# Two gated cross-attention layers with a routed expert stage: expert choice split in two, values and mixture moved, second attention's scores begun ahead of the projection, zero products on TensorE ahead of the first gathered rows

## Chip, cores and metric

The kernel runs on one core of a Trainium2 chip. The metric is the device time of one execution in microseconds. The profile names the engines PE (TensorE, matrix products), PEld (its weight loads), DVE (VectorE), ACT (ScalarE), POOL (GpSimd) and SP (SyncE, which issues most transfers).

## What is computed

Inputs are x (2 x 1024 tokens, width 256) and a context of 2 x 77 rows, with masks. Two layers follow, each a gated cross-attention (16 heads of 16) and a gated feed-forward part. Cut to what matters:

```python
# layer 0: attention with capped logits, then a sum of two of eight experts
u = q @ k.T * scale / sqrt(16);  logits = tanh(u) * exp(log_C)
attn = softmax(where(mask, -inf, logits));  x += tanh(g) * (attn @ v) @ W_out.T
probs = sigmoid(norm(x) @ router_w.T);  topw, sel = top_k(probs, 2)
h = square(relu(norm(x) @ W1[e]));  y = h @ W2[e]      # widths 256 x 4, 512 x 4
x += tanh(g) * sum_over_the_two(y * topw / sum(topw))
# layer 1: attention with projected keys, values and queries, then a low-rank part
kv = ctx @ W_kv + b_kv;  q = norm(x) @ W_q + b_q
x += tanh(g) * (softmax(masked(q @ k.T / 4)) @ v @ W_o + b_o)
x += tanh(g) * (gelu(norm(x) @ U1 @ V1 + b1) @ U2 @ V2 + b2)
```

## The kernel before, in words

The program is written out by hand: every engine has its own list of calls, and semaphores join them. An engine works through its list in order, so a wait in one call holds up every call behind it. The 2048 tokens are cut into BL = 4 blocks of 512 tokens (NT = 4 row tiles of 128 each), two blocks for each batch entry.

**First attention** (`attend0`, TensorE's list; the other engines have matching loops). For each block i and head half g: scores (`score_half`, which calls `quad` and `last_keys`), tanh and exponent on ScalarE, weighted values and sums (`weigh`), reciprocal of the sums on VectorE (`invert`), its spread over the heads (`spread`), the division (`normalise`), and the output product (`project`), which VectorE adds to x (`add`). Beside this run the layer's norm for the experts (`norm_moments`, POOL's `rsqrt`, `normalise_rows`, turned by `turn(1, i, k)`), the routing product (`route`), its exponent (`route_odds`, ScalarE), and the choice of two experts on VectorE: `choose_first` (the best expert, eight linked steps), `choose_second` (the next best, six), TensorE's `rank` (counts tokens ahead) and `place_tokens` (row numbers). "Linked" steps wait for each other by a semaphore. POOL's `scatter(i)` then writes the normalised rows to memory, sorted by expert, with eight indirect transfers.

**Experts.** There are TILES = 39 tiles of 128 sorted rows. SP loads rows into `xg` as soon as `scatter(0)` and `scatter(1)` have landed and the first table is there. For a tile j TensorE turns the rows (`turn_rows`, L927), multiplies (`first_product`, L948), turns the hidden values (`turn_hidden`, L964) and multiplies again (`second_product`, L977). VectorE's part of a tile is `square`, `rows_low_part`, `hidden_low`, and behind these three its list has one extra piece for each tile number j. Tile j + 2's first product needs the rows of VectorE's turn j - 1. Context values of the second layer (`prepare_values`, ScalarE's `widen`, VectorE's `layer1_values`) and keys (`prepare_keys`, `layer1_keys_high`, `layer1_keys_low`) come ahead of the tiles. From tile 23 on POOL gathers finished rows back (`gather(t)`, two indirect transfers for each row tile, into a ring of four), VectorE adds them to x (`mix(i, pair)`), and the norm of the next attention begins: `rsqrt(2, 0)` stands on POOL behind the first four gathers, and the gather of row tile 4 behind it.

**Second attention** (`attend1`). Its scores subtract the row maximum first. For block i + 1 the row scores (`row_scores`) and their maxima on VectorE (`row_max`, `whole_max`, `turn_max`) are worked out while block i is attended. `quad(1, i, g)` waits for the maxima, puts the mask (L565), three products of keys and queries (L571) and the subtracted maximum (L577) into four banks of the accumulator memory. A norm for the low-rank part (`norm_moments(3, i - 1)`, `normalise_rows(3, i - 1)`, `turn(3, i - 1, k)`, ScalarE's `turned_high_copy`, VectorE's `turned_low_part`) runs beside it. The low-rank part ends the program.

`keep_busy(bank, n)` issues n products of a tile of zeros into a bank that nobody reads. `turned_bank` says into which bank a turn goes: those in `LAST_TURNS` use a second one, so their two halves don't wait for each other.

## Time and profile before

| | us |
|---|---|
| median of 3 runs | 456.79 (456.04 to 456.82) |
| profiled execution | 459.37 |
| its span, first to last instruction | 457.5 |
| PE busy in it | 411.2 |
| DVE busy | 283.3 |
| ACT busy | 204.4 |
| POOL busy | 155.0 |

The profile is one execution, so durations are its own. "Busy" counts instructions at work, not how well they use the engine. A timeline row gives the start, the duration (of all instructions that it merges), the engine, the line, what is written from what, how many, and in brackets how long the engine had been idle and what released it. "issue" means that the profile shows no releaser. PEclk is the granted TensorE clock as a share of its upper level.

### The profile page before, as it was taken

Reading aid. Unit: us, or ns where it says so; the run is one execution under the profiler, and the core shown is the slowest. Engines: PE = TensorE matmul, PEld = TensorE weight load, DVE = VectorE, ACT = ScalarE, POOL = GpSimd, SP = SyncE. Lnnn points to the kernel's source line nnn. Section 1 sums busy time; section 2 is a strip of 40 time slices with the busy share of each in tenths; the row PEclk is TensorE's granted clock in tenths of the full one; section 3 lists DMA queues with packets and bytes.
Section 4 is the critical chain, followed back from the end, with each engine's and each line's share of the span. In section 5 each row is a group of like instructions: output and inputs, shape, how many; then the busy total and the mean of one; then the engine's idle time right before and its main releaser. Section 6 shows DMA issues by size and latency. Waiting matters only on the chain. (4 is left out here: it accounts for less than half of the span.)

```text
span 457.5 us, 9208 instructions
## 1 busy us (share of the span) xinstructions
PE 411.2 (90%) x3132; PEld 298.1 (65%) x3132; DVE 283.3 (62%) x722; ACT 204.4 (45%) x331; POOL 155.0 (34%) x214
## 2 busy tenths in 40 slices
PE   6999969886988999899977999998978998999995
PEld 6664737574966998798866878565635555554442
DVE  6569794987466467654665685287587764434322
ACT  2889797521334444344433433521431432345551
POOL 1616687485539200000634120483822301203000
PEclk9999999998599999999988999999999999999999
DMA  5797204023235222322524110521000000000012
GB/s 148 198 317 251 86 1 138 15 92 94 81 113 188 69 71 72 93 70 70 150 70 128 46 59 24 148 80 28 31 1 2 1 0 1 1 1 23 31 56 76
DMA packets 35936, 35.74 MB, mean 78 GB/s; under 512 B 8932, under 2 KB 33588, under 8 KB 35892
## 3 DMA queue, kind: packets, MB, share of 16 engines
q1 hardware_dynamic: 32388, 26.76, 19.3%
q0 software_dynamic: 3072, 8.39, 5.9%
q8 instruction: 28, 0.46, 0.5%
q14 instruction: 16, 0.13, 0.1%
q10 hardware_dynamic: 432, 0.00, 0.0%
HBM read 22.56 MB, written 12.58 MB: 77 GB/s over the span
## 5 line engine op out<-in xcount | busy, mean ns | idle before, releaser
L948 PE MATMUL bank<-big,xt 128*128 x234 | 65.6, 417 | 12.4 <-DVE xt L1785 8.9
L977 PE MATMUL bank<-big,ht 128*128 x468 | 66.7, 293 | 0.0
L977 PEld LDWEIGHTS bank<-big,ht 128*128 128x128 f32 x468 | 59.7, 194 | 0.0
L948 PEld LDWEIGHTS bank<-big,xt 128*128 128x128 f32 x234 | 42.9, 193 | 22.5 <-issue 15.4
L1792 DVE TENSOR_TENSOR ur<-bank,ur 128x512 f32<-128x512 f32 x39 | 26.8, 688 | 43.1 <-ACT ur L1243 43.1
L1243 ACT ACTIVATE ur<-bank 128x512 f32<-128x512 f32 x39 | 23.3, 598 | 64.9 <-PE bank L948 64.9
L1427 POOL DMA_INDIRECT rows_in<-xn,place_u x32 | 32.0, 1000 | 25.4 <-DVE place_u L1677 16.9
L1389 POOL TENSOR_TENSOR veps<-mv,eps_sb 128x4 f32<-128x4 f32 x16 | 4.1, 256 | 106.5 <-DVE mv L1561 91.8
L1434 POOL DMA_INDIRECT z_ring<-rows_out,back_u x16 | 15.4, 962 | 71.0 <-DMA rows_out<-yo 66.5
L665 PE MATMUL bank<-w_out_sb,at 128*128 128x256 f32 x128 | 30.3, 386 | 3.3 <-DVE at L1605 3.3
L1418 POOL TENSOR_TENSOR big<-unit_raw,big 128x256 fp32r<-128x256 f32 x40 | 28.0, 733 | 9.1 <-ACT big L1230 9.0
L1575 DVE TENSOR_SCALAR xn<-xs,mv,rstd 128x256 f32<-128x256 f32 x64 | 25.1, 454 | 8.1 <-issue 4.5
L665 PEld LDWEIGHTS bank<-w_out_sb,at 128*128 128x128 f32 x128 | 23.4, 190 | 8.1 <-DVE at L1605 4.6
L1255 ACT ACTIVATE yo<-bank 128x256 f32<-128x256 f32 x39 | 15.0, 385 | 30.1 <-PE bank L977 30.1
L1370 ACT ACTIVATE work<-bank,b_sb 128x512 f32<-128x512 f32 x32 | 20.3, 685 | 16.7 <-PE bank L1024 16.7
L1798 DVE TENSOR_TENSOR ht<-bank,ht 128x512 fp32r<-128x512 f32 x39 | 26.6, 682 | 1.7 <-ACT ht L1249 1.6
L1597 DVE RECIPROCAL inv_sb<-bank 128x128 f32<-128x128 f32 x16 | 15.3, 954 | 17.7 <-PE bank L639 17.6
L1434 POOL DMA_INDIRECT z_late<-rows_out,back_u x16 | 15.6, 976 | 28.7 <-DMA rows_out<-yo 24.4
L964 PE MATMUL bank<-cst,ur 128*128 128x128 f32 x156 | 25.2, 288 | 0.0
L1249 ACT ACTIVATE ht<-bank 128x512 fp32r<-128x512 f32 x39 | 23.6, 604 | 2.2 <-PE bank L964 2.1
L1172 ACT ACTIVATE work<-bank 128x2048 f32<-128x2048 f32 (+1 forms) x16 | 19.0, 1236 | 9.6 <-PE bank L577 9.2
L1166 ACT ACTIVATE work<-work,ebias,cap 128x2048 f32<-128x2048 f32 (+1 forms) x16 | 22.7, 1452 | 0.0
(283 smaller groups left out, 851.7 us busy)
## 6 DMA issues: line engine op xcount, KB each, us to landing
unit_raw<-in_w SPq DMA_DIRECT2D x24, 256.0 KB, 6.3
xg<-rows_in SPq DMA_DIRECT2D x39, 128.0 KB, 2.0
rows_out<-yo SPq DMA_DIRECT2D x39, 128.0 KB, 1.7
out<-xs SPq DMA_DIRECT2D x8, 256.0 KB, 2.1
xs<-in_x SPq DMA_DIRECT2D x3, 512.0 KB, 5.8
rows_in<-zeros SPq DMA_DIRECT2D x9, 128.0 KB, 5.3
mask_sb<-in_mask SPq DMA_DIRECT2D x1, 616.0 KB, 6.6
xs<-in_x SPq DMA_DIRECT2D x2, 256.0 KB, 2.8
```

Source lines behind the costliest of these rows:

```text
L665: ins = pe.matmul(tile_of(PRJ, t), at[:, g, t * P:(t + 1) * P], w[:, g, :], start=(g == 0), stop=(g == G - 1))
L948: ins = pe.matmul(bank[:, HID[j % 2], :].rearrange("p (n u) -> p n u", n=2), x_part[:, k, :], w, start=(k == term == 0), stop=(k == KE - 1 ...
L964: ins = pe.transpose(bank[:, HT, cs], ur[:, j % 2, cs], ident)
L977: ins = pe.matmul(bank[:, YT, 0:E], h_part[:, cs], w, start=(c == term == 0), stop=(c == 2 * UC - 1 and term == 2), skip_group_check=True)
L1243: nc.scalar.activation(ur[:, j % 2, :], bank[:, HID[j % 2], :], ACT.Relu).then_inc(rectified, 1)
L1249: nc.scalar.activation(ht[:, j % 2, 0, :], bank[:, HT, :], ACT.Copy).then_inc(high, 1)
L1418: nc.gpsimd.tensor_tensor(lo, raw, hi.bitcast(F32), ALU.subtract).then_inc(unit_low, 1)
L1427: nc.gpsimd.indirect_dma_start(xd, bass.IndirectOffsetOnAxis(place_u[:, c, at_tile:at_tile + 1], 0), xn[:, slot[1, i], t, :], None).then_i ...
L1434: nc.gpsimd.indirect_dma_start(z_of(t)[:, c, :], None, yd[0:(EARLY if t < NB * NT else TILES) * P, :], bass.IndirectOffsetOnAxis(back_u[:, ...
L1575: v.tensor_scalar(xn[:, slot[s, i], t, :], xs[:, i * NT + t, :], mv[:, t, 0:1], rstd[:, t:t + 1], ALU.subtract, ALU.mult).then_inc(xn_done, 1)
L1792: v.tensor_tensor(ur[:, j % 2, :], bank[:, HID[j % 2], :], ur[:, j % 2, :], ALU.mult).then_inc(squared, 1)
L1798: v.tensor_tensor(ht[:, j % 2, 1, :], bank[:, HT, :], ht[:, j % 2, 0, :].bitcast(F32), ALU.subtract).then_inc(low, 1)
```

## The change

In the first attention `choose_first` is cut into `choose_begin` (four steps) and `choose_rest` (four steps), and for blocks 0 and 1 other VectorE work goes between them; `rank(0)` moves behind `weigh(0, 2, 1)`. Ahead of the experts, VectorE's keys, moments, values and `place_tokens(2)` change places, ScalarE's `layer1_keys_high` goes ahead of `route_odds(2)`, `widen(1)` begins when half of the first values are done, and TensorE's `prepare_values(1)` moves ahead of the first `turn_rows`, with eight zero products behind it. Among the tiles, `mix`, the two norms and the turns of the second attention move by one or two tiles, and POOL's `rsqrt(2, 0)` moves behind the gathers of row tiles 4 and 5. In the second attention `quad` is cut into `quad_keys` (mask and keys) and `quad_max` (the maximum); the next block's `quad_keys` goes ahead of `project`, and the norm's turn and rows move.

```diff
-LAST_TURNS = ((1, BL - 2), (1, BL - 1), (2, 1))
+LAST_TURNS = ((1, BL - 2), (1, BL - 1), (2, 0), (2, 1))
...
+                elif (s, i, k) == (2, 0, 1):
+                    pe.wait_ge(kv_copied, 6)
...
             def quad(a, i, g):
-
+                quad_keys(a, i, g)
+                quad_max(a, i, g)
+
+            def quad_keys(a, i, g):
+
+                if i >= BL:
+                    return
                 b, n = i // NB, NC * (G * i + g)
                 if n:
                     pe.wait_ge(capped if a == 0 else prob[1], 2 * (G * i + g) - 1)
                 if a == 1:
-                    pe.wait_ge(max_ready, i + 1)
+                    pe.wait_ge(q_low, min(G * (i + 1) + g, G * BL))
                     pe.wait_ge(rowmax, PAIRS * min(G * (i + 1) + g, G * BL))
...
+                if a == 0:
+                    ins.then_inc(scored[0], 1)
+
+            def quad_max(a, i, g):
+
                 if a == 1:
+                    pe.wait_ge(max_ready, i + 1)
...
-                ins.then_inc(scored[a], 1)
+                    ins.then_inc(scored[1], 1)
...
             def prepare_values(b):
...
-                pe.wait_ge(keys_split, 2 * (b + 1))
...
+                    pe.wait_ge(keys_split, 2 * b + part + 1)
...
+                    if part == b == 0:
+                        ins.then_inc(values_begun, 1)
...
+                    weigh(0, i, 1)
                     rank(i - 2)
-                    weigh(0, i, 1)
...
             def attend1():
...
-                    quad(1, i, 0)
+                    if i == 0:
+                        quad_keys(1, 0, 0)
+                    quad_max(1, i, 0)
...
+                    if i + 1 == BL:
+                        turn(3, i - 1, 0)
+                        last_keys(1, i, 1)
+                        turn(3, i - 1, 1)
+                        return
+                    last_keys(1, i, 1)
                     turn(3, i - 1, 0)
-                    last_keys(1, i, 1)
-                    turn(3, i - 1, 1)
-                    if i + 1 == BL:
-                        return
...
                     row_scores(i + 1, 1)
+                    turn(3, i - 1, 1)
                     weigh(1, i, 1)
                     turn_max(i + 1)
                     spread(1, i, 1)
+                    quad_keys(1, i + 1, 0)
                     project(1, i)
...
             attend0()
...
+            prepare_values(1)
+            keep_busy(QUAD[2], 8)
             turn_rows(0)
             rank(BL - 2)
-            prepare_values(1)
             turn_rows(1)
...
-                elif j == TILES - 11:
+                elif j == TILES - 10:
                     turn(2, 0, 0)
-                elif j == TILES - 10:
                     turn(2, 0, 1)
...
             def widen(b):
...
-                    act.wait_ge(kv_done, B + b)
+                    act.wait_ge(values_begun, 1)
...
+                if b:
+                    act.wait_ge(kv_done, B + b)
...
+            layer1_keys_high()
             route_odds(BL - 2)
-            layer1_keys_high()
             widen(1)
...
+                exponent(1, G * i + 1, 0)
                 turned_high_copy(3, i - 1, 0)
-                exponent(1, G * i + 1, 0)
                 exponent(1, G * i + 1, 1)
...
-            rsqrt(2, 0)
             for t in range(RING, NB * NT):
+                if t == RING + 2:
+                    rsqrt(2, 0)
...
-            choose_first(0)
+            choose_begin(0)
             invert(0, 2, 0)
+            choose_rest(0)
+            normalise(0, 2, 0)
             choose_second(0)
-            normalise(0, 2, 0)
+            normalise_rows(1, 1)
             place_tokens(0)
-            normalise_rows(1, 1)
             invert(0, 2, 1)
...
-            choose_first(1)
+            choose_begin(1)
             add(0, 2, range(NT // 2, NT))
+            choose_rest(1)
...
             normalise(0, 3, 1)
+            layer1_keys_low()
             plan_first_table()
             choose_first(BL - 2)
-            add(0, BL - 1, range(0, NT // 2))
+            add(0, BL - 1)
             choose_second(BL - 2)
-            add(0, BL - 1, range(NT // 2, NT))
-            layer1_keys_low()
+            norm_moments(1, BL - 1)
             layer1_values(0)
             rows_low_part(0)
-            norm_moments(1, BL - 1)
+            place_tokens(BL - 2)
+            layer1_values(1)
             rows_low_part(1)
-            layer1_values(1)
-            place_tokens(BL - 2)
+            normalise_rows(1, BL - 1)
             square(0)
-            normalise_rows(1, BL - 1)
             square(1)
...
                     mix(0, 0)
-                elif j == TILES - 13:
+                elif j == TILES - 12:
                     mix(0, 1)
-                elif j == TILES - 12:
+                elif j == TILES - 11:
                     norm_moments(2, 0)
                     normalise_rows(2, 0)
-                elif j == TILES - 11:
+                elif j == TILES - 10:
                     turned_low_part(2, 0, 0)
-                    mix(1, 0)
-                elif j == TILES - 10:
                     turned_low_part(2, 0, 1)
                 elif j == TILES - 9:
                     queries_low(0, 0)
-                    mix(1, 1)
+                    mix(1, 0)
                 elif j == TILES - 8:
                     queries_low(0, 1)
-                    norm_moments(2, 1)
+                    mix(1, 1)
                 elif j == TILES - 7:
                     first_row_max(0, 0)
-                    normalise_rows(2, 1)
+                    norm_moments(2, 1)
                 elif j == TILES - 6:
                     first_row_max(0, 1)
+                    normalise_rows(2, 1)
...
                 invert(1, i, 0)
-                normalise_rows(3, i - 1)
+                if i + 1 == BL:
+                    normalise_rows(3, i - 1)
                 row_max(i + 1, 0)
                 queries_low(i + 1, 1)
                 normalise(1, i, 0)
+                if i + 1 < BL:
+                    normalise_rows(3, i - 1)
+                if i == 1:
+                    mix(3, 0)
                 turned_low_part(3, i - 1, 0)
                 if i == 1:
-                    mix(3, 0)
                     mix(3, 1)
                 turned_low_part(3, i - 1, 1)
```

## Rows read from the trace of the kernel before

**Rows 1.** page, part 1: busy us (share of the span) xinstructions of each engine.

```profile
PE 411.2 (90%) x3132; PEld 298.1 (65%) x3132; DVE 283.3 (62%) x722; ACT 204.4 (45%) x331; POOL 155.0 (34%) x214
```

**Rows 2.** stretches from:to, length, busy (xinstructions) by engine, PEclk, DMA share, GB/s.

```profile
61.19:69.86 8.67, 5.24 (x26) 2.16 (x26) 8.15 (x23) 6.53 (x6) 6.93 (x10) 0.84 0.00 0
...
67.00:70.50 3.50, 3.50 (x10) 0.50 (x2) 2.66 (x12) 0.72 (x2) 1.54 (x3) 0.51 0.00 0
...
94.52:114.08 19.56, 13.94 (x68) 10.98 (x67) 16.05 (x61) 3.71 (x11) 12.71 (x17) 0.91 0.29 91
...
101.40:104.90 3.50, 0.00 (x0) 0.00 (x0) 3.38 (x10) 0.68 (x2) 3.50 (x6) 0.96 0.14 37
...
104.90:108.00 3.10, 3.09 (x13) 2.50 (x14) 1.92 (x8) 0.38 (x1) 0.88 (x2) 0.50 0.36 108
...
114.80:125.00 10.20, 10.20 (x44) 9.51 (x43) 4.17 (x16) 3.73 (x8) 5.75 (x6) 0.50 0.26 91
...
332.00:334.00 2.00, 0.01 (x1) 0.00 (x0) 2.00 (x5) 0.00 (x0) 2.00 (x4) 1.00 0.00 0
```

**Rows 3.** timeline, 60 to 91 us: start, us, engine, line, operation [idle before <-releaser].

```profile
64.28 1.16 PE L650 MATMUL bank<-inv_sb,cst 128*128 128x128 f32 x8 [2.24 <-DVE inv_sb L1597]
...
66.63 0.19 PE L911 MATMUL bank<-chosen_b,tri 128*128 128x40 bf16 x1 [1.19 <-DVE chosen_b L1655]
...
71.91 0.96 DVE L1597 RECIPROCAL inv_sb<-bank 128x128 f32<-128x128 f32 x1 [2.05 <-PE bank L639]
...
90.37 1.04 POOL L1427 DMA_INDIRECT rows_in<-xn,place_u  x1 [3.07 <-DVE place_u L1677]
```

**Rows 4.** timeline, 94 to 127 us: PE around the first gathered rows.

```profile
94.27 1.85 PE L894 MATMUL bank<-rt_raw,xr 128*128 128x8 f32 x16
...
104.91 0.69 PE L927 MATMUL bank<-cst,xg 128*128 128x128 f32 x2 [3.51 <-DMA xg<-rows_in]
...
114.14 1.35 PE L548 MATMUL bank<-cst,xn 128*128 128x128 f32 x8 [2.17 <-DVE xn L1575]
...
116.56 3.42 PE L894 MATMUL bank<-rt_raw,xr 128*128 128x8 f32 x16
...
119.83 2.91 PE L948 MATMUL bank<-big,xt 128*128 x6
...
126.95 1.65 PE L948 MATMUL bank<-big,xt 128*128 x6 [0.87 <-issue]
```

**Rows 5.** timeline, 304 us: four zero products (two passes each) of the second attention.

```profile
304.06 1.16 PE L502 MATMUL bank<-zeros 128*128 128x128 f32 x8
```

**Rows 6.** timeline, 224 to 254 us: expert tiles while the first rows are mixed.

```profile
223.98 1.58 PE L948 MATMUL bank<-big,xt 128*128 x6
...
227.47 1.68 PE L948 MATMUL bank<-big,xt 128*128 x6
...
231.07 1.40 DVE L1810 SCALAR_TENSOR_TENSOR xs<-z_ring,gw,xs 128x256 f32<-128x256 f32 x3 [2.76 <-DMA z_ring<-rows_out,back_u]
...
237.33 1.02 POOL L1434 DMA_INDIRECT z_ring<-rows_out,back_u  x1 [0.19 <-issue]
...
246.84 2.01 PE L948 MATMUL bank<-big,xt 128*128 x6 [2.35 <-DVE xt L1785]
...
253.40 1.55 PE L948 MATMUL bank<-big,xt 128*128 x6
```

**Rows 7.** timeline, 313 to 374 us: second attention.

```profile
313.90 3.72 PE L665 MATMUL bank<-w_out_sb,at 128*128 128x256 f32 x16 [0.78 <-DVE at L1605]
...
334.05 0.37 PE L565 MATMUL bank<-mbT,rows_of_key 64*128 64x512 bf16 x1 [2.04 <-DVE mx L1825]
...
341.19 0.68 DVE L1586 TENSOR_TENSOR first_x<-bank,first_x 128x512 fp32r<-128x512 f32 x1
...
354.98 0.63 PE L548 MATMUL bank<-cst,xn 128*128 128x128 f32 x4 [0.26 <-DVE xs L1616]
...
373.73 2.48 DVE L1825 TENSOR_REDUCE mx<-bank 128x8 f32<-128x512 f32 x4 [0.56 <-PE bank L868]
```

More of the change, by code:

```diff
@@ L299, in flamingo @@
         chain = sem("chain")
-        kv_done, kv_copied = sem("kv_done"), sem("kv_copied")
+        kv_done, kv_copied, values_begun = sem("kv_done"), sem("kv_copied"), sem("values_begun")
         unit_loaded = [sem(f"unit_loaded{u}") for u in range(UNITS)]
@@ L1333, in _ @@
                 take(j)
-                if j == TILES - 11:
+                if j == TILES - 10:
                     turned_high_copy(2, 0, 0)
-                elif j == TILES - 10:
                     turned_high_copy(2, 0, 1)
@@ L1630, in unit_low_part, with choose_begin @@
                                 ALU.subtract).then_inc(unit_low_here, 1)
-            def choose_first(i):
+            def choose_begin(i):
                 tiles, (odd, p, key, w, one1, one2), (m1, k1, m2, k2), wide, lowest = per_block(i)
@@ L1639, in choose_first, with choose_rest @@
                 link(v.tensor_tensor(key, p, wide(m1), ALU.is_equal))
+            def choose_rest(i):
+                tiles, (odd, p, key, w, one1, one2), (m1, k1, m2, k2), wide, lowest = per_block(i)
                 link(v.tensor_tensor(key, key, lowest, ALU.mult))
@@ L1643, in choose_first @@
                 link(v.scalar_tensor_tensor(out=w, in0=one1, scalar=-4.0, in1=p, op0=ALU.mult, op1=ALU.add))
+            def choose_first(i):
+                choose_begin(i)
+                choose_rest(i)
             def choose_second(i):
@@ L2049, in _ @@
                     mix(0, 0)
-                elif j == TILES - 13:
+                elif j == TILES - 12:
                     mix(0, 1)
-                elif j == TILES - 12:
+                elif j == TILES - 11:
                     norm_moments(2, 0)
                     normalise_rows(2, 0)
-                elif j == TILES - 11:
+                elif j == TILES - 10:
                     turned_low_part(2, 0, 0)
-                    mix(1, 0)
-                elif j == TILES - 10:
                     turned_low_part(2, 0, 1)
```

## The prediction

> **What bounds the kernel now.** I read the page first: TensorE is busy for 90% of the span, VectorE for 62% [rows 1]. The end is set by TensorE wherever it runs without holes, so I then looked, with the table of stretches and the timeline, for TensorE's holes and for stretches at the lower of its two clock levels. A granted clock of 1.00 is the 2.4 GHz level, 0.50 the 1.2 GHz level. There are three places that the change touches.
>
> Place A, 60 to 127 us. TensorE waits 2.24 us for a reciprocal that stands on VectorE behind eight linked steps of the expert choice, then 1.19 us for the second half of that choice, with a product of the attention queued behind the wait [rows 3]. Then the clock is at 0.51 for 3.5 us [rows 2]. At 104.91 TensorE has waited 3.51 us for the first gathered rows, at 114.14 another 2.17 us for normalised rows [rows 4]; the clock is at 0.50 in 104.9 to 108.0 and in 114.8 to 125.0 [rows 2].
>
> Place B, 224 to 254 us. A tile of the expert loop takes 227.47 - 223.98 = 3.49 us when nothing disturbs it; the next four tiles take 253.40 - 227.47 = 25.93 us [rows 6]. VectorE waits 2.76 us there for gathered rows, and POOL begins the gathers of row tiles 4 and 5 only at 237.33, behind the `rsqrt(2, 0)` that waits for VectorE's moments [rows 6].
>
> Place C, 287 to 400 us, the second attention. TensorE waits 0.78 us for the last `normalise` ahead of each projection, and in block 1 2.04 us for row maxima [rows 7].
>
> **Place A, the choice and rank(0).** From 61.19 to 69.86 VectorE is busy 8.15 of 8.67 us [rows 2]; the change puts the same operations in another order, with `invert(0, 2, 0)` at the head. So that block of work still ends near 69.9, but `spread(0, 2, 0)` can start near 62.2 instead of 64.28, `weigh(0, 2, 1)` no longer stands behind `rank(0)`, and TensorE reaches the sums that `invert(0, 2, 1)` needs before VectorE does. The 2.05 us that VectorE waited for them at 71.91 [rows 3] go. One more piece comes from TensorE's order: `spread(0, 2, 1)` now finds TensorE free when the reciprocal ends, about 0.9 us of queue; together 2.9 us. Further on, half of `choose_first(1)` moves behind the second half of `add(0, 2)`, which lets the sums of the next block start earlier, but VectorE does the same total; I count 0 for it (bounds 0 and 0.9 us) and take 2.85 us for the start of `scatter(1)`, now 90.37 [rows 3], so 87.5. POOL must have ended `scatter(0)`: eight descriptors and a split unit after 69.9, near 83, so POOL is free. What is late next is VectorE.
>
> **Place A, keys, values and first rows.** From 94.52 to 114.08 (`normalise(0, 3, 1)` to `normalise_rows(1, 3)`) VectorE is busy 16.05 of 19.56 us, idle 3.51 [rows 2]. The change fills the idle time: `layer1_keys_low` goes before the table (its product and ScalarE's copy, now put ahead of `route_odds`, are ready then), the moments and the first values stand where VectorE waited for the gathered rows, and `normalise_rows(1, 3)` comes before `square(0)`. Some 61 linked operations keep a hole of about 0.02 us each, so I take 2.3 of the 3.51 us (bounds 0 and 3.5). `prepare_values(1)` now runs without the 3.51 us wait before it; splitting `widen` costs no operation, one semaphore step only, at nothing: ScalarE is idle for 2.82 of the 3.5 us at 101.4 [rows 2], and if that cover went it would be below 0.1 us.
>
> The eight zero products: four cost 1.16 us [rows 5], eight 2.3 us at most. They lie between the values' end (near 100.4) and the first rows (scatter 2.85 us earlier, so near 102.1 instead of 104.9 [rows 4]); they overrun the rows by up to 0.6 us, which is hidden because VectorE reaches `rows_low_part(0)` only near 104. Without that cover they cost 0.6 us, and 2.3 us if rows were waiting already.
>
> The clock. At 1.2 GHz eight transposes took 1.35 us, sixteen small routing products 3.42 us (1.85 us at 94.27, at 2.4 GHz), a first product 2.91 us (1.65 us at 126.95) [rows 4]. From 114.14 to 119.83 there lie 5.69 us; at the full clock I work out 1.1 + 1.0 (rows and hidden transposes) + 1.85 = 3.95, so 1.7 us, and 1.25 us for the first product behind it: 2.95 us if TensorE stays at the upper level, 0 if it falls as before. Both holes of 3.5 and 2.2 us are gone in the new order, two of about 1 to 2 us stay; I take 2.95. Place A: 2.85 + 2.3 + 2.95 = 8.1 us (bounds 2.9 and 10.5).
>
> Here a rule speaks against the change. The Trainium skill, "TensorE: Matmul & The Clock Gate" (Part 1: The HAM clock gate), says that the monitor's count runs freely and doesn't restart with the kernel, so where it throttles varies from run to run. The trace agrees so far: a hole of 2.0 us at 332.0 left the clock at 1.00, one of 2.1 us at 112 was followed by 0.50 [rows 2]. By the rows alone the place gives 8.1 us; by that rule the holes that stay can still cost a fall, and the place gives 5.2.
>
> **Place B.** Undisturbed, four tiles are 4 x 3.49 = 13.96 us, with two turns (1.2 us) and one query product (1.5 us) 16.7 us; 25.93 - 16.7 = 9.2 us are lost. Three edits act together. `mix(0, 1)` one tile later: its last row tile lands at 231.07 [rows 6], when VectorE would get there, so the 2.76 us wait goes. `rsqrt(2, 0)` behind gathers 4 and 5: four indirect transfers issue from about 228.3, some 5 us with 1.02 us each [rows 6] and a gap, done by 233.4, before VectorE has the moments near 236.5; so the rsqrt isn't late, and the mixes of tile 4 and 5, two tiles later too, find their rows (TensorE's 2.35 us wait at 246.84 [rows 6] goes, and the lower clock with it). What stays: the norm itself holds VectorE for about 4.8 us, POOL's rsqrt between, and TensorE waits about 1.6 us for its rows. `turn(2, 0, 1)` in another bank beside `turn(2, 0, 0)` saves a tile of delay and costs no work. The second norm moves by one tile beside two row maxima; VectorE had 1.4 us to spare there, I count 0.5 us lost. So 9.2 - 1.6 - 0.5 = 7.1 us (bounds 3.5 and 9.2).
>
> **Place C.** `quad_keys` ahead of `project` fills the 0.78 us hole, in three blocks: 0 to 2.3 us. But in blocks 0 and 1 the next thing TensorE needs is VectorE's `add` behind a norm (at 354.98 it waits for it [rows 7]), so there it gives 0. It also delays the projection by some 0.6 us. Behind its new waits only `project(1, i)` stands; the row maxima they want are done by then. The other edit: `normalise_rows(3, i - 1)` behind `row_max(i + 1, 0)` removes the 2.04 us wait at 334.05 [rows 7]. But `turn(3, i - 1, 1)` is now issued behind `row_scores(i + 1, 1)`, while VectorE's order keeps `turned_low_part(3, i - 1, 1)` ahead of `row_max(i + 1, 1)`: VectorE must wait for scores, turn and ScalarE's copy. In block 1 that subtraction, 341.19 now, would end near 341.3, so of the gain of 2 us 0.4 are left. In block 2 the maxima start at 373.73, right after the scores [rows 7]; in the new order scores end near 373.3, the rest scores 0.7 later, turn 0.65, copy 0.6, subtraction 0.7: 375.9, so 2.15 us late, and invert, spread and projection with it; the early scores give back 0.7. Sum: 0.4 gained, 1.45 lost, so 1.0 us lost (bounds 2.3 gained, 4.3 lost).
>
> **The sum.** 8.1 + 7.1 - 1.0 = 14.2 us. The profiled execution took 459.37 us (its span 457.5), 2.6 us more than the median of 456.79; 459.37 - 14.2 = 445.2, and on the median's scale 442.6 us.
>
> **Rivals.**
> 1. The clock falls once or twice more in place A, or a hole of 2 us at 378 in block 2 makes it fall in C. For it: the holes left and [rows 2]; against: the zero products fill the largest. Price 2.95 in A, 1.7 in C: 445.6 to 447.3.
> 2. The mixes only move their wait: the gathers land when the queue lets them, and the norm's hole grows with the mixes behind it. For it: rows at 231.07 land with no time to spare; against: gathers 4 and 5 come 9 us earlier. Place B then gives 3.5: 446.2.
> 3. Slower: the second attention becomes VectorE's, at the one point `turned_low_part(3, i - 1, 1)` ahead of `row_max(i + 1, 1)`. In blocks 1 and 2 each TensorE hole of 2.15 us would bring a stretch at the lower clock, 1.7 us each: 7.7 us lost. It decides the sign once A and B together give less than 7.7, say 2.9 + 3.5: 456.79 + 1.3 = 458.1. Against it: the waits of A and B stand on rows, and block 1 has a gain to set against it.
> 4. The zero products don't do what the change says, the clock behind them is 0.50 as before, and they only cost time: A gives 8.1 - 2.95 - 0.6 = 4.6, 446.1.
>
> **Numbers.** Forecast 442.6 us: 0.52, its own range 438 to 445.5. Rival 1: 0.18, rival 2: 0.12, rival 4: 0.08; rival 3: 0.03; a mix of these that ends within 0.2% of before (0.9 us, about what a measurement of this kernel can tell from no change): 0.03; the rest, 0.04, is that C gains as much as its holes allow, near 439. The range runs from 437.5 to 450.0, which takes in rivals 1, 2 and 4 and two of them together. Faster 0.94, same 0.03, slower 0.03.
>
> **What would show it.** Right: TensorE's wait for the first gathered rows below 1 us and the clock at 1.00 behind it; the first product of tile 2 near 113 instead of 119.8; the four tiles from the 28th on in some 18 to 19 us instead of 25.9, with no wait for z rows on VectorE; in block 2 of the second attention VectorE idle before `row_max` for over 2 us. Wrong: a clock of 0.50 between 100 and 125 us for over 3.5 us, POOL late with `rsqrt(2, 0)`, or a second attention that is shorter than before by more than 1 us.

## The result, and the profile after

The changed kernel takes 450.16 us (median of 4 runs, 449.50 to 451.51) against 456.42 us (4 runs of the kernel before beside it, 454.61 to 456.82): ratio 0.9874, 95% interval 0.9837 to 0.9912, so 5.8 us less by the ratio. I had forecast 14.2 us less and a range of 437.5 to 450.0. The sign is right, the size is not. Here and below the ratios leave out executions more than 1.5% above the fastest of the same kernel; the profiled ones of A alone (456.12 us) and of C alone (463.68 us) in experiment 1 are among them.

The profiled execution took 450.67 us, its span is 448.9 us: 8.6 us less than the profiled span of before (457.5). Busy times are nearly those of before [rows 1]: the change moves work, it doesn't remove any.

```profile
span 448.9 us, 9241 instructions
PE 406.9 (91%) x3148; PEld 293.9 (65%) x3148; DVE 283.1 (63%) x722; ACT 204.4 (46%) x331; POOL 155.3 (35%) x214
```

**Place A after.** TensorE's rows from 101 to 123 us, then VectorE's two rows ahead of the first gathered rows' low part:

```profile
101.38 0.24 PE L935 MATMUL bank<-chosen_b,ones 128*128 128x32 bf16 x4
104.25 0.41 PE L949 MATMUL bank<-cst,xg 128*128 128x128 f32 x2 [2.64 <-DVE xt L1817]
105.99 4.61 PE L970 MATMUL bank<-big,xt 128*128 x12 [1.33 <-issue]
110.43 1.04 PE L550 MATMUL bank<-cst,xn 128*128 128x128 f32 x8
112.26 1.95 PE L916 MATMUL bank<-rt_raw,xr 128*128 128x8 f32 x16
114.07 1.65 PE L970 MATMUL bank<-big,xt 128*128 x6
120.01 2.92 PE L970 MATMUL bank<-big,xt 128*128 x6 [1.31 <-issue]
```

```profile
102.92 0.39 DVE L1932 TENSOR_TENSOR vd<-bank,bv_rows 128x256 f32<-128x256 f32 x1
103.35 0.42 DVE L1933 TENSOR_TENSOR vd<-bank,bv_rows 104x256 f32<-104x256 f32 x1
103.69 0.41 DVE L1817 TENSOR_TENSOR xt<-bank,xt 128x256 fp32r<-128x256 f32 x1
```

The two long waits of [rows 4] are gone (3.51 us for the first rows, 2.17 us for the normalised rows), and two others stand there: 2.64 us for the low part of the first rows (L1817), which VectorE now does behind the moments and the first values, and 1.33 us ahead of the first product. The first product of tile 2 starts at 114.07 instead of 119.83 (forecast: near 113), the routing products take 1.95 us instead of 3.42. But the clock falls twice all the same, once behind those two waits and once behind the 1.31 us at 120.01. The table of stretches (busy time per engine and instructions, then PEclk, DMA share, GB/s); the first row is the stretch in which [rows 2] has 0.51:

```profile
67.00:70.50 3.50, 2.48 (x20) 1.43 (x20) 3.29 (x13) 3.11 (x4) 0.68 (x2) 1.00 0.10 14
101.60:104.20 2.60, 0.02 (x1) 0.00 (x0) 2.53 (x12) 0.21 (x1) 1.31 (x3) 1.00 0.38 104
106.00:110.00 4.00, 4.00 (x11) 3.19 (x12) 2.48 (x7) 0.60 (x1) 3.08 (x4) 0.57 0.24 84
119.00:124.00 5.00, 3.99 (x16) 3.31 (x16) 0.70 (x2) 1.03 (x3) 0.00 (x0) 0.66 0.19 56
332.00:334.00 2.00, 0.23 (x11) 0.00 (x0) 1.83 (x6) 0.00 (x0) 0.00 (x0) 1.00 0.04 8
334.00:338.00 4.00, 3.45 (x16) 2.34 (x16) 1.83 (x4) 0.60 (x1) 0.00 (x0) 0.61 0.01 2
369.00:373.00 4.00, 3.72 (x20) 2.83 (x24) 1.78 (x3) 0.60 (x1) 0.00 (x0) 0.57 0.00 0
```

**Place B after.** No wait for z rows is left, the clock is 1.00 throughout; what stays is the norm (TensorE waits 1.53 us for its rows) and half a microsecond ahead of some tiles. The rows answer to [rows 6]; the mixture is VectorE's, `rsqrt` POOL's:

```profile
226.90 1.79 DVE L1842 SCALAR_TENSOR_TENSOR xs<-z_ring,gw,xs 128x256 f32<-128x256 f32 x4
227.30 1.66 PE L970 MATMUL bank<-big,xt 128*128 x6 [0.51 <-issue]
233.05 0.20 POOL L1412 TENSOR_TENSOR veps<-mv,eps_sb 128x4 f32<-128x4 f32 x1 [5.99 <-DVE mv L1585]
236.04 1.09 PE L550 MATMUL bank<-cst,xn 128*128 128x128 f32 x8 [1.53 <-DVE xn L1599]
237.68 1.66 PE L970 MATMUL bank<-big,xt 128*128 x6 [0.54 <-issue]
```

**Place C after.** In blocks 1 and 2 VectorE waits for the second turn ahead of the row maxima (3.41 us in block 2; in block 1 0.59 us, behind a mixture), TensorE then waits 2.14 us for the maxima, and right behind that wait the clock is 0.50: eight spreading products take 2.04 to 2.08 us instead of 1.16 (the time at 1.00, in the rows of experiment 4).

```profile
334.37 0.69 PE L902 MATMUL bank<-cst,mxs 128*128 128x128 f32 x4 [2.14 <-DVE mxs L1898]
335.24 2.08 PE L664 MATMUL bank<-inv_sb,cst 128*128 128x128 f32 x8 [0.18 <-DVE inv_sb L1621]
...
364.52 0.69 DVE L1610 TENSOR_TENSOR late_x<-bank,late_x 128x512 fp32r<-128x512 f32 x1 [3.41 <-ACT late_x L1164]
365.13 2.48 DVE L1857 TENSOR_REDUCE mx<-bank 128x8 f32<-128x512 f32 x4
369.28 1.11 PE L902 MATMUL bank<-cst,mxs 128*128 128x128 f32 x4 [2.14 <-DVE mxs L1898]
370.19 2.04 PE L664 MATMUL bank<-inv_sb,cst 128*128 128x128 f32 x8
```

**The 8.6 us by place.** I read the start of the same work in both timelines and subtract:

| work | before | after | ahead by | so the place gave |
|---|---|---|---|---|
| first product, seven tiles ahead of the first query | 217.01 | 212.13 | 4.88 | A: 4.9 |
| first query product | 252.00 | 241.24 | 10.76 | B: 5.9 |
| maxima product, block 0 | 288.80 | 277.94 | 10.86 | 0.1 |
| maxima product, block 3 | 385.76 | 377.36 | 8.40 | C: -2.5 |
| end of the span | 457.5 | 448.9 | 8.6 | 0.2 |

My terms were 8.1, 7.1 and -1.0. The table is of one pair of executions and of places in the program, not of hunks of the change: what an execution loses to the lower clock is in it too, and that differs between executions of one order (experiments 1 and 6).

### The profile page after: what moved, and what is told of

Same layout as the page of the kernel before. It is cut to its first block and busy times, and to the rows that moved or that the text cites. A ratio compares the mean times of both kernels' runs of the same rounds, so it can differ in the third digit from the quotient of the medians.

```text
span 448.9 us, 9241 instructions
## 1 busy us (share of the span) xinstructions
PE 406.9 (91%) x3148; PEld 293.9 (65%) x3148; DVE 283.1 (63%) x722; ACT 204.4 (46%) x331; POOL 155.3 (35%) x214
## 5 line engine op out<-in xcount | busy, mean ns | idle before, releaser
L999 PE MATMUL bank<-big,ht 128*128 x468 | 64.9, 288 | 0.0
L999 PEld LDWEIGHTS bank<-big,ht 128*128 128x128 f32 x468 | 57.8, 189 | 0.0
L970 PEld LDWEIGHTS bank<-big,xt 128*128 128x128 f32 x234 | 43.8, 196 | 20.7 <-issue 13.4
L550 PE MATMUL bank<-cst,xn 128*128 128x128 f32 x120 | 18.3, 279 | 5.7 <-DVE xn L1599 3.0
L986 PE MATMUL bank<-cst,ur 128*128 128x128 f32 x156 | 23.5, 273 | 0.0
```

The costliest lines, as they stand in the source:

```text
L970: ins = pe.matmul(bank[:, HID[j % 2], :].rearrange("p (n u) -> p n u", n=2), x_part[:, k, :], w, start=(k == term == 0), stop=(k == KE - 1 ...
L986: ins = pe.transpose(bank[:, HT, cs], ur[:, j % 2, cs], ident)
L999: ins = pe.matmul(bank[:, YT, 0:E], h_part[:, cs], w, start=(c == term == 0), stop=(c == 2 * UC - 1 and term == 2), skip_group_check=True)
```

## Experiments

Ratios are to the kernel before, run beside each kernel, with 95% intervals. Its runs there have a median of 455.1 to 456.6 us.

**1. The places one by one.** Hunks of the change alone: A (values, zero products, `widen`, choice, VectorE's order to tile 2), B (mixture, `rsqrt`, turn), C (`quad_keys`, order of `attend1`).

```
a_alone:  + prepare_values(1); keep_busy(QUAD[2], 8)  + choose_begin/choose_rest ...
b_alone:  + elif j == TILES - 12: mix(0, 1) ...  + if t == RING + 2: rsqrt(2, 0)
c_alone:  + quad_keys(1, i + 1, 0)  + row_scores(i + 1, 1); turn(3, i - 1, 1) ...
ab:       the hunks of a_alone and b_alone
```

> Only place A's edits (choice split, values and zero products moved, widening split) on the kernel before. Theory 1, the places add up and the profiled pair shows each rightly: the tile that starts at 217.01 before and at 212.13 after gives place A 4.9 us, so about 451.7 us against 456.6. Theory 2, the profiled run of before lost about 2.5 us to stretches at the lower clock that its other runs do not lose, and they lie in place A: 2.4 us, about 454.2. My prediction had 8.1 us, 448.5.

> Only place B's edits (mixes, rsqrt and the turn of the first block moved by a tile or two). From the two traces the place gives 10.8 - 4.9 = 5.9 us: 450.7 us. If the gain is only a wait that the earlier first rows of place A have shortened, under 3 us: 453.6 or more. My prediction had 7.1 us, 449.5. In both cases VectorE should not wait for z rows and the clock should stay at 1.00 from 215 to 260 us.

> Only place C's edits (keys' half of the scores ahead of the projection, the row scores ahead of the second turn, the norm behind the first maxima). Theory 1, VectorE waits for the second turn ahead of the row maxima, TensorE for the maxima and the clock falls behind that wait in blocks 1 and 2: 2.1 us lost, 458.7 us, with two waits of about 2.1 us at the transposes of the maxima and two stretches at 0.50 behind them. Rival, the loss in the traces comes from what places A and B hand on, and C itself is neutral or gains its 0.7: 455.9 to 456.6. My prediction had 1.0 us lost, 457.6.

> The changed kernel with the second attention (place C) as it was before, so places A and B alone. If the timed gains of A and B alone multiply (0.9919 x 0.9913): 448.7 us of 456.3. If C's 2.5 us, as the stages' starts show them, are lost in every run of the changed kernel: 447.7, below the changed kernel's 450.2; if they are not, no less than 450.

Measured: A 0.9919 (0.9883 to 0.9956), B 0.9913 (0.9882 to 0.9944), C 1.0027 (0.9998 to 1.0056), A with B 0.9855 (0.9812 to 0.9898). In microseconds of 456: A -3.7, B -4.0, C +1.2, A with B -6.6 where the product says -7.6. So the places add up within their intervals, and in the timed runs the middle values of A and B are below what the two timelines show (4.9 and 5.9): B's interval, 2.6 to 5.4 us, leaves 5.9 out, A's, 2.0 to 5.3 us, takes 4.9 in. A with B took 449.3 us, between the two times that were expected, and can't be told from the changed kernel (0.9855 against 0.9874). C alone shows what it shows in the whole change: waits of 2.13 us for the maxima and 0.50 behind them in both blocks.

The start times within C tell more. From the maxima product of block 0 to that of block 3 it takes 96.96 us before (96.94 in its second profile), 97.02 with A alone, 99.61 with C alone, 99.42 in the changed kernel. But it takes 98.02 us with B alone and 98.25 with A and B, though both have place C as it was: behind the old wait for the maxima in block 1, which left the clock at 1.00 in the kernel before ([rows 2], [rows 7]), the clock falls there. TensorE of A with B, and one stretch of it (length, PE busy, PEclk, DMA share, GB/s):

```profile
320.27 0.37 PE L567 MATMUL bank<-mbT,rows_of_key 64*128 64x512 bf16 x1 [2.09 <-DVE mx L1839]
322.00:323.00 1.00, 1.00 (x10) 0.50 0.00 0
```

So beside A and B, C costs 99.42 - 98.25 = 1.2 us in these profiles; the 2.5 us of the table are its cost against an execution whose clock didn't fall there. Nor does the new wait always bring a fall: in after_kept (experiment 6), with the changed kernel's place C, the clock falls behind the 2.14 us in block 1 and stays at 1.00 behind the 2.13 us in block 2, and the stretch takes 98.38 us.

**2. Without the zero products.**

```diff
-            keep_busy(QUAD[2], 8)
             turn_rows(0)
```

> The changed kernel without the eight zero products in place A. If they do nothing (the clock falls at 106 us with and without them, since the hole lies behind them): within 0.5 us of the changed kernel, 449.7 to 450.7, and the wait for the first rows' low part longer by up to 2 us on TensorE. If they keep the clock up in what follows: a longer stretch at 0.50, 451.5 to 453. If they are in the way of the first rows: 448.

450.54 us, ratio 0.9883 (0.9852 to 0.9914): no difference that can be told from the changed kernel. In the profile the lower clock begins near 103 us and lasts to 110, in the changed kernel from 106 to 110, yet the fifth tile's first product starts at 126.23 against 126.24. Whether the zero products shorten the stretch at 0.50 is not shown: A alone has them, and there it lasts from 104 to 110.

**3. The order in place A.** rows_first changes VectorE alone, rows_zero also moves the zero products.

```diff
-            norm_moments(1, BL - 1)
-            layer1_values(0)
             rows_low_part(0)
+            norm_moments(1, BL - 1)
+            layer1_values(0)
```

```diff
-            keep_busy(QUAD[2], 8)
             turn_rows(0)
             rank(BL - 2)
             turn_rows(1)
+            keep_busy(HID[0], 8)
```

> The changed kernel with only VectorE's order changed (low part of the first rows ahead of the moments and values); the zero products stay ahead of the first rows. If the late low part alone made the clock fall at 106 us: clock 1.00 from 100 to 112 us and the fifth tile near 124.7, as with the zero products behind the second rows. If the wait of 1.33 us ahead of the first product is a register load that has nothing queued in front of it: that wait stays, with the zero products behind the rows it goes; the fifth tile between 125 and 126.

> The changed kernel with VectorE taking the low part of the first gathered rows ahead of the third norm's moments and the first values, and the eight zero products behind the second pair of rows instead of ahead of the first. Theory, place A lost its clock gain to two waits that the new order itself makes (2.64 us for that low part, 1.33 us ahead of the first product, both in front of the stretch at 0.50 from 106 us): both waits below 1 us, the clock at 1.00 from 100 to 112 us, the eight transposes of the last norm at 108.6 instead of 110.43, and 1.8 to 3 us less in all, 447.2 to 448.4 against 450.2. Rival, the clock falls there whatever TensorE does before, or VectorE sets the end of the place: within 0.5 us of the changed kernel.

rows_first: 450.17 us, 0.9856 (0.9810 to 0.9902); rows_zero: 449.90 us, 0.9875 (0.9844 to 0.9907). TensorE of rows_zero, and two of its stretches:

```profile
102.17 0.44 PE L949 MATMUL bank<-cst,xg 128*128 128x128 f32 x2 [1.72 <-DMA xg<-rows_in]
103.63 0.41 PE L949 MATMUL bank<-cst,xg 128*128 128x128 f32 x2 [0.76 <-DVE xt L1817]
103.88 1.95 PE L502 MATMUL bank<-zeros 128*128 128x128 f32 x16
105.59 1.64 PE L970 MATMUL bank<-big,xt 128*128 x6
108.64 1.66 PE L970 MATMUL bank<-big,xt 128*128 x6 [1.42 <-DVE xt L1817]
```

```profile
105.00:113.00 8.00, 6.44 (x44) 5.30 (x42) 6.53 (x24) 2.94 (x6) 5.36 (x7) 1.00 0.36 115
234.00:239.00 5.00, 4.31 (x19) 3.39 (x17) 2.29 (x5) 1.96 (x4) 2.04 (x3) 0.66 0.39 123
```

The wait for the low part is 0.76 us instead of 2.64, the 1.33 us ahead of the first product are gone where zero products are queued in front of it (in rows_first they stay, and the clock falls), and the clock is 1.00 to the fifth tile, which starts at 124.72 instead of 126.24 (123.42 in the kernel of experiment 5). So the mechanism is as expected in this profile and in that of `both` (experiment 5), where the clock is 1.00 from 98 to 128 us as well. It is no guarantee: in `best` (experiment 5 too), with the zero products in the same place behind waits of 1.78 and 0.83 us (here 1.72 and 0.76), the clock falls at 103 us and the zero products take 3.46 us instead of 1.95. The median doesn't show the gain here; in this execution the clock falls at 235 us, where the changed kernel's did not.

**4. The maxima.** keep_max fills the wait, max_ahead removes it.

```diff
+                elif i:
+                    xT_ready(3, i - 2)
+                    keep_busy(max_bank(i), 6)
+                pe.wait_ge(split_max, 2 * (i + 1))
```

```diff
+                row_max(i + 1, 1)
                 turned_low_part(3, i - 1, 1)
                 if i + 1 == BL:
                     break
-                row_max(i + 1, 1)
                 whole_max(i + 1)
                 invert(1, i, 1)
+                if i == 1:
+                    mix(3, 1)
```

> The changed kernel with six zero products ahead of the transposes of the maxima in blocks 1 and 2, so the wait of 2.14 us for the maxima stays as it is and TensorE is busy in it. If the clock behind the wait is a large part of place C's loss: no 0.50 in 318 to 386 us and 2 x 1.7 = 3.4 us less, 446.8. If TensorE's rate there is not what bounds the block (VectorE and ScalarE do): within 0.7 us of the changed kernel.

> The changed kernel with VectorE's row maxima of the second half ahead of the second turn's low part, and block 1's last mixture behind the reciprocal. Theory, the maxima are late because VectorE waits 3.41 us (block 2) for that turn: they start some 2.5 us earlier, TensorE's wait at the transposes of the maxima falls from 2.14 to under 0.5 us in both blocks, the clock stays at 1.00 behind it, and the gain is 2 x (1.85 + 1.7) = 7.1 us at most, 3.5 us if the clock's share is given back elsewhere: 443 to 446.7. Rival, the time goes to the next wait (the normalised sums ahead of the projection, the add behind it): 449.5 or more.

keep_max: 449.92 us, 0.9872 (0.9843 to 0.9900). TensorE of it, block 1: the maxima are as late as in the changed kernel, but the products behind them run at the upper level.

```profile
332.51 1.60 PE L502 MATMUL bank<-zeros 128*128 128x128 f32 x12
334.72 0.66 PE L903 MATMUL bank<-cst,mxs 128*128 128x128 f32 x4 [0.60 <-DVE mxs L1899]
335.58 1.16 PE L664 MATMUL bank<-inv_sb,cst 128*128 128x128 f32 x8 [0.21 <-DVE inv_sb L1622]
```

Block 0 to block 3 takes 97.47 us, so of C's 2.5 us in the profile the two falls of the clock are 99.42 - 97.47 = 1.95 and the late maxima themselves 0.5. The median moves by 0.2 us only, so what these falls cost in the timed runs is not shown.

max_ahead: 446.66 us, 0.9810 (0.9773 to 0.9847), 3.5 us less than the changed kernel by the medians, 2.9 by the ratios (the intervals just meet). VectorE, then TensorE, block 2:

```profile
360.86 2.48 DVE L1857 TENSOR_REDUCE mx<-bank 128x8 f32<-128x512 f32 x4 [1.54 <-PE bank L890]
363.76 0.68 DVE L1610 TENSOR_TENSOR late_x<-bank,late_x 128x512 fp32r<-128x512 f32 x1
...
365.41 0.66 PE L902 MATMUL bank<-cst,mxs 128*128 128x128 f32 x4
366.43 1.16 PE L664 MATMUL bank<-inv_sb,cst 128*128 128x128 f32 x8 [0.36 <-DVE inv_sb L1621]
```

The maxima begin with the scores, TensorE's wait for them is gone in both blocks, and block 0 to block 3 takes 93.90 us: 5.5 less than the changed kernel and 3.1 less than before. With VectorE's order made to fit, place C's new order is a gain in the profile; in the timed runs max_ahead (0.9810) is 2 us below A with B (0.9855), with intervals that overlap.

**5. Both orders, and one step more.** `both` is rows_zero with max_ahead. `best` adds two edits of place A:

```diff
+            rows_low_part(1)
             place_tokens(BL - 2)
             layer1_values(1)
-            rows_low_part(1)
...
                 if j == 0:
+                    load(3)
                     rank(BL - 1)
```

> The two orders together (first rows' low part first and the zero products behind the second rows; row maxima ahead of the second turn's low part, last mixture behind the reciprocal). If they act at places of their own, their gains add: 1.8 to 3 and 3.5 to 7, so 440 to 445 us against 450.2. If one only moves the other's lower clock to another place, no more than the better of the two.

> The kernel of the two orders together, and beside it: the registers of tile 3 loaded ahead of the last rank, and the second rows' low part ahead of the placing. If the 1.39 us ahead of the first product of tile 3 are that load and the 1.41 us ahead of the first product of tile 1 are VectorE's order, both go to under 0.5 us and the fourth tile starts 1 to 2.5 us sooner: 441.5 to 443 us against 443.8. If VectorE sets the tiles behind it, the start of the sixth tile doesn't move and the time is 443.8 within 0.6.

both: 443.84 us, 0.9735 (0.9703 to 0.9767); best: 441.56 us, 0.9683 (0.9634 to 0.9732). Both beat the changed kernel and the kernel before beyond their intervals. By the ratios the two orders bring 6.3 us together, where one by one they brought 0 and 2.9; both also lies clear of rows_zero and max_ahead, which ran beside it. In its profile the clock doesn't fall before 438 us. Whether best beats both is not settled: the intervals overlap, and the fifth tile starts at 123.58 us in best and at 123.42 in both. The 1.39 us ahead of tile 3's first product are gone in best, so they were the load of its registers, but in its profile the clock fell at 103 and at 113 us and took them back, and behind them the fifth tile waits 1.22 us for VectorE in best as in both.

**6. How much of the lower clock do ordinary runs have?** The kernel before profiled again; and both kernels with zero products put into place A's waits, nothing else moved.

```diff
 before_kept:
+            keep_busy(QUAD[2], 14)
             turn_rows(0)
...
             first_product(1)
+            keep_busy(YT, 9)
 after_kept:
             rank(BL - 2)
+            keep_busy(HID[0], 10)
             turn_rows(1)
+            keep_busy(HID[0], 5)
...
                     rank(BL - 1)
+                    keep_busy(LAST_KEYS, 6)
```

> The kernel before once more, for a second profile. If the stretches at 0.50 belong to the waits of the program, they lie at 67, 104, 114, 234 and 248 us again. If only some do and others come by chance, the profiled run of before (459.37 us, 2.6 us over its median) had more of them than most runs, and this one has at least one fewer and takes about 456 to 457 us.

> The kernel before with zero products in place A's two waits on TensorE (fourteen ahead of the first gathered rows, nine ahead of the last norm's transposes), nothing else moved. In its profile the clock should stay at 1.00 from 104 to 126 us and the first product of tile 2 should start near 117 instead of 119.83. If ordinary runs lose the same 2.95 us to the lower clock there as the profiled run does: 453.3 us against 456.2. If they lose much less, and the profiled run of before stands over its median for that reason: the profiled time falls by about 3 us and the median by under 1.

> The changed kernel with zero products in the waits that its own order makes in place A (ten ahead of the second rows, five ahead of the first product, six ahead of the first product of tile 3), nothing else moved. The clock should stay at 1.00 from 100 to 125 us. If the two stretches at 0.50 there cost what the rows show (first products of 3.26 to 4.6 us for 12 instead of some 3.2, 2.92 instead of 1.65): 2 to 3 us less, 447.4 to 448.2 against 450.2. If the time behind them is set by VectorE, or ordinary runs do not have them: within 0.7 us of the changed kernel.

before_again took 460.63 us in its profiled execution, where 455.1 is the median of the runs beside it. Of the two expectations the first holds: the clock falls at the same five places, at the first of them for longer (64 to 71 us instead of 67 to 70). Three of them:

```profile
114.00:126.00 12.00, 10.96 (x49) 10.27 (x50) 5.87 (x20) 3.73 (x8) 6.98 (x8) 0.57 0.25 88
234.00:239.00 5.00, 4.39 (x18) 3.85 (x19) 3.47 (x14) 1.47 (x3) 1.85 (x3) 0.66 0.10 30
248.00:253.00 5.00, 5.00 (x23) 4.49 (x24) 2.77 (x5) 1.47 (x3) 0.17 (x1) 0.66 0.25 75
```

Yet the places don't belong to the program alone. B alone has place A of the kernel before, and TensorE's wait for the first gathered rows is as long (3.51 us in [rows 4]), but in its profile the clock stays at 1.00 for 18 us behind it:

```profile
106.59 0.44 PE L929 MATMUL bank<-cst,xg 128*128 128x128 f32 x2 [3.56 <-DMA xg<-rows_in]
104.00:124.00 20.00, 13.47 (x88) 10.88 (x88) 15.11 (x53) 5.76 (x13) 12.40 (x16) 1.00 0.33 107
```

before_kept holds the clock from 104 to 123 us (it falls at 124, behind a wait of 1.34 us), tile 2's product starts at 118.06 instead of 119.83 and 120.73. The last two rows are its first product seven tiles ahead of the first query and that query's product:

```profile
102.27 3.29 PE L502 MATMUL bank<-zeros 128*128 128x128 f32 x28
112.47 2.17 PE L502 MATMUL bank<-zeros 128*128 128x128 f32 x18
118.06 1.64 PE L948 MATMUL bank<-big,xt 128*128 x6
...
216.15 1.58 PE L948 MATMUL bank<-big,xt 128*128 x6
...
247.18 0.39 PE L495 MATMUL bank<-first_x,wq 128*128 128x512 f32 x1
```

Its profiled execution took 455.44 us, 4 to 5 us less than the two of before, but its ratio is 0.9971 (0.9938 to 1.0003): 1.3 us. Little of the 4 to 5 us lies in place A: at 216.15 it is 0.9 us ahead of before (217.01), at the first query 4.8 (252.00). In between is place B, where nothing was changed; its seven tiles take 31.03 us here, 34.99 and 35.61 in the two profiles of before. In this execution the clock doesn't fall there, and VectorE doesn't wait for the rows of the second mixture. after_kept: 448.95 us, 0.9826 (0.9784 to 0.9869), 1.2 us less than the changed kernel by medians, 2.2 by ratios; the intervals overlap, so its two theories are not told apart. Its clock is 1.00 from 98 to 114 us and then falls to 118, though TensorE had waited no longer than 0.3 us since 102. Each execution's mean granted clock goes along with its time. Over 65 executions of the kernel before in four groups of runs it lies between 0.964 and 0.987, the median is 0.979; the two profiled ones had 0.972 and 0.968. The 7 executions at 0.972 or less have a median of 458.1 us, the 24 at 0.983 or more 455.3.

## Why the prediction was wrong

**Place A, keys, values and first rows: right on VectorE, wrong on TensorE.** `scatter(1)` starts at 86.44 (forecast 87.5; 1 us better. The clock did not fall at 67 us, which I had not counted: it falls near there in the five profiles with the old order of place A, in none of the eleven with the new one). VectorE ends the last norm's rows at 107.91 instead of 114.08: 6.2 us sooner, 3.9 from the part ahead and the 2.3 that I had taken. The step that failed is the one on the clock: "Both holes of 3.5 and 2.2 us are gone in the new order, two of about 1 to 2 us stay; I take 2.95." The paragraph before it had written that VectorE reaches `rows_low_part(0)` only near 104 us, and counted that as cover for the zero products. It is a hole for TensorE: the second rows need the first rows' low part, so TensorE stands from 101.6 to 104.25, and the zero products lie ahead of that hole, not in it. A second hole I had not seen at all: the register load of the first product, hidden before behind the 3.17 us of the values' second half, which the change moved away; it shows as 1.33 us. In all six profiles with this order (the changed kernel, A alone, A with B, no_zeros, keep_max, max_ahead) the clock falls behind these waits, between 102 and 111 us; behind the 1.31 us at 120 it falls in five of them, not in A with B. Place A gave 4.9 of 8.1 in the profile. Where the order was mended, the fifth tile starts 7.2 to 8.5 us sooner than before (131.90 against 124.72 and 123.42), so the 8.1 was there to be had. Rival 1, the clock falling again in place A, is what came, and its price of 2.95 us is about what was missing (3.2).

By the rule of the Trainium skill that I had weighed, "TensorE: Matmul & The Clock Gate" (Part 1: The HAM clock gate), the place would have given 5.2; the profile shows 4.9. The rule's other half, that the place of a fall varies from run to run, agrees with the 3.51 and 3.56 us for the same rows, one followed by 0.50 and one not; the count itself is in no row here.

**Place B: right in kind, 1.2 us too large.** The waits for z rows are gone, `rsqrt` waits for VectorE and isn't late, the norm's wait is 1.53 us (forecast 1.6). The seven tiles up to the first query take 29.1 us instead of 35.0, 5.9 less instead of 7.1. The rest is ahead of tiles: 0.29, 0.51 and 0.54 us that the profile puts to "issue", where I had 0.5 in all. But the 9.2 us that I read as lost were those of one execution: before_kept's loses some 4 us less in the same order, without the falls at 234 and 248 us, and timed alone B brings 4.0 us (2.6 to 5.4).

**Place C: the mechanism to the point, the clock left out.** That `row_scores` ahead of the turn makes the maxima late is in the text ("375.9, so 2.15 us late"); VectorE waits 3.41 us and TensorE 2.14, in block 1 too, where I had counted the gain as larger than the loss. By the table C cost 2.5 us, 1.95 of them the two falls of the clock that stood in rival 3 at 1.7 each, and not in my sum. Of the 2.5, A and B without C lose 1.3 to a fall of their own (98.25 against 96.96 us). Beside them C costs 1.2 us, by the timed runs of C alone 1.2 as well (interval -0.1 to 2.6), so near the forecast of 1.0, but in part by luck: my parts were late maxima without a fall. max_ahead shows that the one point named in rival 3 was the cause: with the maxima ahead of that low part, C gains.

**The scale.** "459.37 - 14.2 = 445.2, and on the median's scale 442.6" carried the whole sum of one execution over to the median. That execution ran at a mean clock of 0.972, and much of what I counted in A and B was time at 0.50 in it. Other executions don't lose all of that: before_kept's place B takes 4.0 us less than before's in the same order, and B alone's place A runs at 1.00 from 104 to 124 us, where before's was at 0.50 for some 13 us. Profile to profile the change brought 8.7 us, by medians 6.3: some 2.4 us of the miss are this. The account of this pair: 3.2 in A, 1.2 in B, 1.2 in C (2.5 less 1.0, less the 0.3 of the two small rows) and 2.4 of scale are 8.0 us; 14.2 - 6.3 = 7.9 was missing. The share of A is that of one execution: at the product of the table's first row, A with B is 7.7 us ahead of before (209.28 against 217.01) and A alone 3.2 (213.80).

Left open: where in the unprofiled executions the clock falls (only their mean is known), what decides that a wait is followed by a fall, and why the profiled ones of before lie so low. The 0.8 us that the changed kernel loses between the fifth tile (5.7 ahead) and 212 us (4.9 ahead) need no cause of their own: that stretch takes 85.1 us in the profile of before, 85.9 in the changed kernel's, and between 84.3 and 87.1 in all sixteen profiles.

## What to carry to other kernels

When a wait is removed, follow each engine past it: work moved into another engine's idle time stands in front of something there, and what it delays is the next wait (a low part behind moments, maxima behind a low part). Filler that is to hold the clock belongs into the hole that is left, so find that hole in the new order first (in two of the three profiles with the zero products there the clock held). And before a term read from one profiled execution goes to the median, compare that execution's mean clock with the other runs', and profile the same order again: time at the lower clock is partly its own.

## What was not expected of the hardware

The mean granted clock of one unchanged program differed from 0.964 to 0.987 between executions, with 2.7 us between the medians of its two ends (458.1 and 455.3 us). One and the same wait is followed by a fall in one execution and not in another (3.51 and 3.56 us in place A, 2.04 and 2.09 in place C). And the load of two registers ahead of a product costs TensorE 1.31 to 1.39 us in the changed kernel, rows_zero and both when nothing is queued in front of it (1.08 where the rows before it ran at 0.50, 1.53 in B alone), none or 0.29 us with zero products there (rows of after_kept):

```profile
102.00 2.48 PE L502 MATMUL bank<-zeros 128*128 128x128 f32 x20
105.02 1.28 PE L502 MATMUL bank<-zeros 128*128 128x128 f32 x10
106.58 1.67 PE L970 MATMUL bank<-big,xt 128*128 x6 [0.29 <-issue]
```
